# Expert weights split by half pieces during attention, the first expert tile started among the last attention tiles, and row transposes first in the first attention

### What does this kernel compute?

```python
x = x + _L0_xattn_ref(_layernorm(x, axis=-1), ctx_768, ...)
x = x + _L0_ffn_ref(_layernorm(x, axis=-1), ...)
x = x + _L1_xattn_ref(_layernorm(x, axis=-1), ctx_768, mask_BxS2_bf1, ...)
x = x + _L1_ffn_ref(_layernorm(x, axis=-1), L1_ffn_W, L1_ffn_b, L1_ffn_Wg, L1_ffn_bg)

# the experts
gate_scores = jax.nn.softmax(jnp.einsum('bsd,ed->bse', x, Wg) + bg, axis=-1)
topk_scores, topk_idx = jax.lax.top_k(gate_scores, 2)
expert_outputs = jnp.einsum('bsd,eod->bseo', x, W) + b
selected = jnp.take_along_axis(expert_outputs, topk_idx[..., None], axis=2)
output = jnp.sum(selected * topk_scores[..., None], axis=2)
```

### What was edited?

Three things are changed.

1. A weight piece is half as wide (one half of an expert, 128 x 256). Two pieces ride on each of six attention tiles (24 to 29): one goes into the unused right half of the third probability bank, one into the unused right half of the row bank. The last five pieces, the router's among them, go through the score banks in tile 30.
2. Tile 0 of the experts is routed behind attention tile 30. Its first two products (four experts) are issued by TensorE on either side of the probability transposes of attention tile 31, ahead of that tile's output matmuls. The experts' banks are assigned anew for it, and the waits at their start are cut up to fit.
3. In attention zero TensorE transposes the rows of tile t+3 (and a feed-forward weight piece) ahead of the first two groups of probabilities of tile t, and ScalarE copies the rows ahead of those probabilities. The title of the change calls it attention one; the code is the first attention.

The order in which the stages' generators are stepped:

```diff
@@ finish, tensor @@
             steps(a, NT - 2)
             steps(m, 3)
-            steps(a, 2)
+            steps(a, 1)
+            steps(m, 2)
+            steps(a, 1)
             steps(m, 1)
             steps(a)
             steps(m)
@@ finish, scalar @@
             steps(m, 3)
-            steps(a, 3)
+            steps(a, 1)
+            steps(m, 1)
+            steps(a, 2)
             steps(m, 1)
@@ finish, gpsimd @@
-            steps(m, 1)
+            steps(m, 2)
             steps(a, 2)
```

Attention zero:

```diff
@@ attention0, tensor @@
-                    if t.ok():
-                        probs_T(t, 0)
-                        probs_T(t, 1)
                     if new.ok():
                         pe.wait_ge(s_xn, new.of(lambda n: n + 1))
...
                         if piece(t) is not None:
                             fw.transpose(pe, X, piece(t))
+                    if t.ok():
+                        probs_T(t, 0)
+                        probs_T(t, 1)
@@ attention0, scalar @@
-                    if t.ok():
-                        if t.t0 >= 2:
-                            act.wait_ge(s_PV, t.of(lambda n: n - 1))
-                        probs(0)
-                        probs(1)
                     if new.ok():
...
                         act.copy(xnT[new.p][:].rearrange("p k n -> p (k n)"), X[:, 0:D]).then_inc(s_xTe, 1)
-                        if piece(t) is not None:
-                            fw.high(act, X, piece(t))
+                    if t.ok():
+                        if t.t0 >= 2:
+                            act.wait_ge(s_PV, t.of(lambda n: n - 1))
+                        probs(0)
+                        probs(1)
+                    if new.ok() and piece(t) is not None:
+                        fw.high(act, X, piece(t))
```

Attention one:

```diff
@@ attention1 @@
-    W_AT = {NT - 2: range(0, 6), NT - 1: range(6, 9)}
+    W0, NWT = NT - TPB, 6
...
+        def beside(t):
+            return t.t0 - W0 if 0 <= t.t0 - W0 < NWT else None
+
+        behind, spare = R[2][:, D:2 * D], X[:, D:2 * D]
+        rest = [(2 * NWT + i, S[i // 2][:, i % 2 * D:(i % 2 + 1) * D]) for i in range(2 * NE + 1 - 2 * NWT)]
+
+        def filled(n):
+            return min(n - n % 2 + 2, 2 * NE + 1)
@@ tensor, probs_T @@
+                if k == 2 and W0 < t.t0 <= W0 + NWT:
+                    pe.wait_ge(mw.s_l, 2 * (t.t0 - W0) - 1)
+                if k == 2 and beside(t) is not None:
+                    mw.transpose(pe, behind, 2 * beside(t))
@@ tensor, body @@
                 if t.ok():
                     probs_T(t, 2)
+                if t.t0 == W0 + NWT:
+                    pe.wait_ge(s_E, 4 * NT)
+                    for n, bank_ in rest:
+                        mw.transpose(pe, bank_, n)
+                if W0 < t.t0 < W0 + NWT:
+                    pe.wait_ge(mw.s_l, 2 * (t.t0 - W0))
                 if new.ok():
...
+                if beside(t) is not None:
+                    if not new.ok():
+                        pe.wait_ge(s_xl, NT)
+                    mw.transpose(pe, spare, 2 * beside(t) + 1)
+                if new.ok():
                     for k in range(KT):
...
+                if t.t0 == NT - 1:
+                    yield
                 if nxt.ok():
                     scores(nxt, 1)
                     scores(nxt, 2)
                     scores(nxt, 3)
-                for n in weights_at(t)[0:3]:
-                    if n == 0:
-                        pe.wait_ge(s_E, 4 * NT)
-                    mw.transpose(pe, S, n)
...
-                for n in weights_at(t)[3:6]:
-                    mw.transpose(pe, S, n)
@@ scalar, body @@
                     for k in range(3):
                         probs(t, k)
+                if beside(t) is not None:
...
+                    mw.high(act, behind, 2 * beside(t))
+                if t.t0 == W0 + NWT:
+                    for n, bank_ in rest:
+                        act.wait_ge(mw.s_T, filled(n))
+                        mw.high(act, bank_, n)
+                    mw.bias_high(act)
                 if a.ok():
                     exps(a, 0)
...
+                if beside(t) is not None:
+                    mw.high(act, spare, 2 * beside(t) + 1)
                 if a.ok():
                     for g in range(1, 4):
                         exps(a, g)
@@ vector, body @@
                 probs(1)
+                if beside(t) is not None:
+                    dve.wait_ge(mw.s_h, 2 * beside(t) + 1)
                 probs(2)
+                if beside(t) is not None:
...
+                    mw.low(dve, behind, 2 * beside(t))
+                if t.t0 == W0 + NWT:
+                    for n, bank_ in rest:
+                        dve.wait_ge(mw.s_h, filled(n))
+                        mw.low(dve, bank_, n)
+                    mw.bias_low(dve)
                 top(3)
+                if beside(t) is not None:
+                    dve.wait_ge(mw.s_h, 2 * beside(t) + 2)
                 if (t + 3).ok():
                     remainder(t + 3)
+                if beside(t) is not None:
+                    mw.low(dve, spare, 2 * beside(t) + 1)
```

The weights' helper and the experts:

```diff
@@ MoeWeights @@
     def part(self, high, n):
-        if n < NE:
-            return (self.wh if high else self.wl)[:, :, n * D:(n + 1) * D]
+        if n < 2 * NE:
+            return (self.wh if high else self.wl)[:, n % KT, n // KT * D:(n // KT + 1) * D]
...
+    def transpose(self, pe, bank, n):
+        pe.wait_ge(self.s_in[n // NE], 16)
+        if n < 2 * NE:
+            for m in range(2):
+                last = pe.transpose(bank[:, m * P:(m + 1) * P],
+                                    self.raw[:, n // KT, m, n % KT * P:(n % KT + 1) * P], self.ident[:])
@@ moe @@
-        X, T, GL, GT, BO = ps[4:7] + ps[0:1], ps[3], ps[1], ps[2], ps[7]
+        X, T, GL, GT, BO = ps[0:2] + ps[4:6], ps[3], ps[2], ps[6], ps[7]
@@ tensor @@
-                if t.t0 == 0:
-                    pe.wait_ge(mw.s_b, 2)
-                    pe.wait_ge(s_PTe, 3 * NT)
-                    pe.wait_ge(s_y2, NT)
-                if t.ok():
+                if t.ok() and t.t0 != 0:
                     experts(t, 0)
...
                 if t.ok():
-                    experts(t, 1)
+                    if t.t0 != 0:
+                        experts(t, 1)
...
             for t in range(FIRST, LO):
                 body(At(t))
                 yield
+                if t == -1:
+                    pe.wait_ge(s_E1, 4 * NT)
+                    experts(At(0), 0)
+                    yield
+                    experts(At(0), 1)
+                    yield
@@ vector @@
-                    if a.t0 <= 4:
-                        dve.wait_ge(s_x1, a.t0 + 1 if a.t0 < 4 else NT)
+                    if a.t0 < 8:
+                        dve.wait_ge(s_x1, a.t0 + 1)
...
+            dve.wait_ge(s_x1, NT)
             pipeline(dve, body, LO, LAST, LO, HI)
```

More of the change, by code:

```diff
@@ L1229, in attention1 @@
         yb = [place(f"a1_yb{i}", [P, D]) for i in range(2)]
-        def weights_at(t):
-            return W_AT.get(t.t0, ())
+        def beside(t):
[4 more added lines that the diff above has]
+            return min(n - n % 2 + 2, 2 * NE + 1)
         def heads(u):
@@ L1328, in body @@
                     last.then_inc(s_y, 1)
-                for n in weights_at(t)[3:6]:
-                    mw.transpose(pe, S, n)
             for t in range(FIRST, LAST + 1):
-                body(At(t))
+                yield from body(At(t))
                 yield
@@ L1359, in body @@
                         probs(t, k)
+                if beside(t) is not None:
+                    if beside(t) == 0:
+                        act.wait_ge(s_vl, 4 * B)
+                        act.wait_ge(s_S, 4 * W0)
+                    mw.high(act, behind, 2 * beside(t))
[4 more added lines that the diff above has]
+                    mw.bias_high(act)
                 if a.ok():
@@ L1374, in body @@
                         exps(a, g)
[L1375 to L1378, removed]
             def high(b, q):
@@ L1487, in body @@
                 probs(1)
+                if beside(t) is not None:
+                    dve.wait_ge(mw.s_h, 2 * beside(t) + 1)
                 probs(2)
+                if beside(t) is not None:
+                    if beside(t) == 0:
+                        dve.wait_ge(s_y, W0)
+                    mw.low(dve, behind, 2 * beside(t))
[4 more added lines that the diff above has]
+                    mw.bias_low(dve)
                 top(3)
+                if beside(t) is not None:
+                    dve.wait_ge(mw.s_h, 2 * beside(t) + 2)
                 if (t + 3).ok():
                     remainder(t + 3)
+                if beside(t) is not None:
+                    mw.low(dve, spare, 2 * beside(t) + 1)
                 b = t + 4
@@ L1498, in body @@
                                       ALU.subtract, ALU.mult).then_inc(s_xn, 1)
[L1499 to L1502, removed]
                 old, new, done = t + -1, t + 5, t + -2
@@ L1547, in vector @@
                 yield
```

(42 more changed lines are left out.)

### What did one profiled run look like?

How to read it: one execution, slowest core, us unless ns; L and a number is a source line. 1 busy time by engine, 2 the same in 40 slices (tenths; PEclk the granted TensorE clock), 3 DMA queues, 4 the chain that set the end, 5 groups by cost and what they waited for, 6 DMA issues and landing times.

```text
span 1124.9 us, 21027 instructions
## 1 busy us (share of the span) xinstructions
PE 1045.4 (93%) x6538; PEld 887.2 (79%) x6538; DVE 940.4 (84%) x2536; ACT 698.8 (62%) x1831; POOL 482.3 (43%) x543
## 2 busy tenths in 40 slices
PE   7999999998799879787898999999999889999997
PEld 5877787887588656443798999999999877777786
DVE  6798998887776799899566899999998778888885
ACT  2666767765455889577876678778777423333333
POOL 2344445342000578675001356666665434433343
PEclk8999999999899999788798999999999989999999
DMA  9000000000224486699301411011100000000000
GB/s 287 8 2 2 1 1 1 1 2 1 109 116 161 159 284 247 236 356 320 93 1 52 122 50 47 2 48 48 48 1 2 1 1 29 19 19 19 19 19 29
DMA packets 50648, 83.31 MB, mean 74 GB/s; under 512 B 4716, under 2 KB 36288, under 8 KB 50560
## 3 DMA queue, kind: packets, MB, share of 16 engines
q1 hardware_dynamic: 49183, 81.43, 21.2%
q10 hardware_dynamic: 1376, 0.79, 0.3%
HBM read 45.98 MB, written 36.23 MB: 73 GB/s over the span
## 4 chain that ended last, share of the span: by engine, by line
PE 43%; DVE 5%; issue 1%; ACT 1%; DMA 1%; POOL 1%; DVEq 0%; POOLq 0%; ACTq 0%
PE m_ps L2438 13%; PE a_ps L1325 10%; PE a_ps L1268 10%; PE f_ps L2339 5%; PE a_ps L1283 3%; PE m_ps L2466 1%; DMA k_raw<-vw_scratch 1%; PE m_ps L2486 1%; PE a_ps L1302 1%; DVE m_xl L2636 1%; PE m_ps L2475 0%; DVE m_ls L2599 0%; DVE m_g L2623 0%; DVE m_sel L2612 0%; DVE a_mx L1467 0%
## 5 line engine op out<-in xcount | busy, mean ns | idle before, releaser
L1348 ACT ACTIVATE a_U<-a_ps,a_mx 128x80 f32<-128x80 f32 x512 | 125.7, 330 | 27.8 <-DVE a_mx L1467 24.9
L1410 POOL TENSOR_TENSOR a_xrs<-a_xve,mhalf 128x1 f32<-128x1 f32 x32 | 31.7, 989 | 154.6 <-DVE a_xve L1528 154.6
L2543 POOL TENSOR_TENSOR m_half<-m_half 128x512 f32<-128x512 f32 x32 | 41.0, 1282 | 130.0 <-ACT m_half L2503 130.0
L1417 POOL TENSOR_TENSOR a_U<-a_U,a_rc 128x1280 f32<-128x1280 f32 x32 | 74.7, 2334 | 33.7 <-DVE a_rc L1457 33.7
L2510 ACT ACTIVATE m_ex<-m_ls 128x8 f32<-128x8 f32 x32 | 6.7, 209 | 129.2 <-DVE m_ls L2599 129.2
L2438 PE MATMUL m_ps<-m_wh,m_xh 128*128 128x512 f32 x256 | 86.6, 419 | 0.0
L1075 DVE TENSOR_SCALAR a_U<-a_ps 128x320 f32<-128x320 f32 x128 | 59.2, 483 | 28.5 <-PE a_ps L868 20.6
L2186 POOL TENSOR_SCALAR f_sg<-f_sg 128x1024 f32<-128x1024 f32 x24 | 37.0, 1542 | 105.1 <-ACT f_sg L2075 104.6
L2438 PE MATMUL m_ps<-m_wh,m_xl 128*128 128x512 f32 x256 | 80.9, 397 | 0.0
L2438 PE MATMUL m_ps<-m_wl,m_xh 128*128 128x512 f32 x256 | 80.3, 394 | 0.0
L961 PEld LDWEIGHTS a_ps<-vals,a_PT 128*128 128x128 f32 x640 | 76.4, 192 | 2.0 <-issue 0.4
(11 more groups left out here) (270 smaller groups left out, 3329.3 us busy)
## 6 DMA issues: line engine op xcount, KB each, us to landing
up_scratch<-f_ub SPq DMA_DIRECT2D x24, 512.0 KB, 2.9
f_ul<-up_scratch SPq DMA_DIRECT2D x24, 512.0 KB, 5.5
key_scratch<-p_keys SPq DMA_DIRECT2D x8, 640.0 KB, 6.6
vw_scratch<-p_vw SPq DMA_DIRECT2D x16, 320.0 KB, 5.8
k_raw<-key_scratch SPq DMA_DIRECT2D x8, 640.0 KB, 5.4
k_raw<-vw_scratch SPq DMA_DIRECT2D x4, 1280.0 KB, 6.0
h_scratch<-f_hh SPq DMA_DIRECT2D x8, 512.0 KB, 2.7
h_scratch<-f_hl SPq DMA_DIRECT2D x8, 512.0 KB, 3.2
```

Source lines behind the costliest of these rows:

```text
L1348: last = act.activation(U[a.p][:, h * KP:(h + 1) * KP], bank(a, g)[:, (h % 4) * KP:(h % 4 + 1) * KP], ACT.Exp, bias=mx[a.p][:, h:h + 1])
L1417: pool.tensor_tensor(heads(U[a.p]), heads(U[a.p]), rc[a.p][:].unsqueeze(2).broadcast_to([P, H, KP]), ALU.mult).then_inc(s_N, 1)
```

### How fast was the old version?

| what | value |
|---|---|
| median of 3 runs | 1132.56 us (1131.32 to 1134.66) |
| profiled execution, its own time | 1126.59 us |
| its span in the trace | 1124.9 us |
| TensorE matmul, busy share | 93% |
| VectorE, busy share | 84% |
| ScalarE, GpSimd, busy share | 62%, 43% |
| attention zero, 15 to 275 us: TensorE busy, VectorE busy | 247.21 us, 222.72 us |
| attention one, 820 to 850 us: TensorE busy, VectorE busy | 30.00 us, 26.20 us |
| seam, 880 to 902 us: TensorE busy, granted clock | 18.82 us, 0.92 |
| experts, 902 to 960 us: TensorE busy, granted clock | 54.45 us, 0.94 |
| experts, 960 to 1020 us: TensorE busy, granted clock | 59.38 us, 1.00 |

### Faster or slower?

New time over old: 0.9889, so faster.

The changed kernel took 1119.98 us (median of 4 runs, 1117.18 to 1123.39) against 1131.94 us for the kernel before (1129.52 to 1134.66): a ratio of 0.9889, with a 95% interval from 0.9849 to 0.9929. A second measurement gave 1124.54 against 1137.98 us, ratio 0.9889 again (0.9858 to 0.9919). So the change is worth 12 to 13 us, 1.1%: small, but clear of both intervals.

A forecast was written before the change was run, and what follows sets the result against it. The prediction took TensorE to set the pace in attention one, with that breaking at the seam to the experts. 1132.6 - 9 (seam) + 1 (new waits) - 3 (attention zero) = about 1121.5 us, between 1112 and 1130.

The forecast's parts named there:

- 9 us back at the seam between attention one and the experts: Seam from attention one to the experts: 9 us of 12.7 us of idleness and slow work on TensorE return.
- 1 us lost in the attention tiles that carry the weight pieces: Attention one's tiles with weight pieces: 1 us taken off for new waits there.
- 3 us gained in attention zero: Attention zero: rows first removes most of TensorE's 7.4 us of waits for the copied row tile; 3 us counted as gained.
- the discount: Attention zero: only 3 of 7.4 us counted, as VectorE ends the normalised row 0.18 us before TensorE opens its tile.
- The inventory of 8.1 us idle and 4.6 us at low clock, 12.7 us: Seam: TensorE idle about 8.1 us in three waits, plus slow stretches of 1.6 and 3.0 us; 12.7 us together.
- the 3.18 us wait for the output copy: Seam: TensorE stands still 3.18 us for the copy that frees the output bank, then runs slowly.
- the two expert products cover waits: Seam: two whole expert products and a tile's routing give TensorE work to cover the waits; part of the 9 us.
- the 3.19 us for the second expert tile's remainder: Seam: TensorE stands still 3.19 us for the second expert tile's remainder, then runs slowly.
- routing as a serial chain: Seam: some wait stays because routing is still a serial chain, so 9 of 12.7 us return.
- the 0.8 us that the forecast gave them: Attention tiles with half pieces: about 0.8 us a tile more on VectorE, held by its 13% of room.
- The way it could have gone wrong: Early row costs 0.4 us in 32 tiles, exponentials held up 1 us in six, seam returns 8: 1136 us; slower 0.07.

### Why the forecast of the total was right, and two of its terms were not

The forecast was 1121.5 us, from three terms: 9 us back at the seam between attention one and the experts, 1 us lost in the attention tiles that carry the weight pieces, 3 us gained in attention zero. The kernel took 1119.98 us. Both mechanisms were right. By the traces both sizes were off, and the total came out right because the errors went opposite ways: 3.3 us more gained in attention zero, 2.5 us less at the seam. So that it came so close was luck. (The timed run of the seam's part alone, 8.1 us, doesn't show the second error.)

**The main cause.** The change took out TensorE's waits in two places, and by the traces each is worth about half. Attention zero shortened from 242.9 to 236.6 us, because ScalarE copies the transposed rows before two banks of probabilities; the reorder alone took 6.0 us off the kernel (ratio 0.9947). The stretch from attention one's first score to the end shortened from 514.0 to 508.5 us; all of the change but the reorder took 8.1 us off (ratio 0.9929). The product of the two ratios is that of the whole within its interval. How the time divides is less sure than that both count: the 8.1 us may be 6.1 to 10.0 by its interval, and a kernel with the whole change but ScalarE's old order in attention zero, which should have kept the same gain, was only 2.6 us faster than the kernel before (ratio 0.9977, 0.9948 to 1.0006). That difference stays open.

**Attention zero, forecast 3 us, measured about 6.** The mechanism was right: TensorE stood waiting for ScalarE's copy of the row, 7.4 us in all, and this went down to 1.7 us. With ScalarE's order put back and TensorE's new order kept, the waits were 7.1 us and the stage took 242.9 us as before, so the copy's place is needed for the gain. What was mis-sized is the discount: the forecast took more than half of the 7.4 us off for the normalised row, which VectorE finishes only 0.18 us ahead of its new, earlier use. It does end only 0.18 us ahead in the trace after (158.09 and 158.27), and TensorE waits nowhere in that stretch for it. As the code reads, VectorE's row follows score products that TensorE itself issues earlier in the tile, so when TensorE's tile gets shorter, the row comes earlier with it; that this is why the slack stayed the same wasn't tried by itself. What the change did cost is waits for VectorE's clipped scores, up from 1.1 to 3.6 us. The listed waits net to 3.2 us, near the forecast's 3, but they leave short waits out: by the distances between starts, an estimate, the query products lost 8.5 us of delay and the score products gained 1.2 to 2.5.

**The seam, forecast 9 less 1, measured 5.5.** The inventory of 8.1 us idle and 4.6 us at low clock, 12.7 us, was a fair one: after the change 5.7 us idle and about 1.6 us of slow matmuls are left of it. Two items went as forecast: the 3.18 us wait for the output copy in the last attention tile fell to 0.34 us and its slow stretch vanished (a wait of 1.47 us one tile earlier is new), and the two expert products cover waits; issued late, they leave a wait of 3.10 us and a stretch of 511.4 instead of 508.5 us. By the traces the half pieces bring 3.5 us (510.5 with the experts' steps at their old places), the early routing with the products 2.0 us more, where traces with the same code agree within 1.2 us. The term was too large for a wait that was not taken away but moved: the 3.19 us for the second expert tile's remainder came back as 1.69 us at the fourth tile, with the slow matmuls behind it (a product of three pairs took 2.70 us there, 919.01 to 921.71, against 1.47 us at 910.42, and the small matmuls beside it 0.4 us more). The forecast put what stays down to routing as a serial chain. The cause was another: GpSimd's order. The experts' row scales and the sum of the first tile's halves stood in its queue behind attention norms, which waited up to 4.80 us for VectorE; VectorE waited 4.6 us for the row scales and, in the middle of the routing, 0.9 us for the sum. With GpSimd's steps put in VectorE's order, and nothing else, these waits are gone and the stretch took 502.4 us, 6.0 us less than the 508.4 of a second trace of the changed kernel. So the forecast's 9 us were there to be had: 11.6 us from the kernel before.

**The tiles with pieces, forecast 1 us of waits, measured none.** TensorE is busy 45.00 of the 45 us from 835 to 880, VectorE 38.26; its two subtractions of 0.42 us in each of these tiles are the 0.8 us that the forecast gave them. The pieces take their place in the tile (8.87 us between two tiles' first transposes, 868.13 and 877.00, against 8.43 before, 864.00 and 872.43), which is only the transposes' own time, moved from the end.

**The way it could have gone wrong**, a row needed earlier than VectorE has it in all 32 tiles and exponentials held up by the pieces, happened in neither place.

**Why the two profiles alone mislead.** Their spans differ by 3.2 us, not 12, because after attention zero the profiled execution of the changed kernel ran at a granted clock of 0.50 for some 25 us, the one before for some 10 us (39.3 and 32.6 us from the last query product to the first gate product). The change isn't needed for that: with attention zero put back the stretch took 39.0 us, and with the new order but the experts' first products issued late it took 32.5 us. Whether the new order changes how often the long form comes isn't shown.

### What carries over to other kernels?

When the work of two stages is interleaved, give every engine the same interleaving: here GpSimd, though busy only 43% of the time, took the steps in another order than VectorE and held up the routing, and putting its steps in VectorE's order was worth as much by the traces (6.0 us) as the change at that seam (5.5 us). Where one engine has several copies to make, the one that another engine waits for goes first; here this was worth 6 us with no instruction added or removed. Compare two profiles stage by stage, from the same instruction to the same instruction, and check a stage that the change doesn't touch against other executions before explaining it: the untouched stretch from the first gate product to attention one's first score took 318.2 to 324.7 us, a spread as large as either gain.

### What did the runs show of the hardware that had not been expected?

The same instructions in the pauses after attention zero ran at either clock from one trace to another: ten traces without filling had 32.5 to 32.6 us there (three of them, granted clock 0.80 to 0.86 from 275 to 300 us) or 39.0 to 39.5 us (seven, 0.54 to 0.64), and each length came with the old and with the new order in attention zero. In the longer form TensorE falls to its lower level (0.50, 1.2 of 2.4 GHz) among the last attention tiles, behind a pause of 1.49 us (the trace after the change):

```profile
268.09 1.13 PE L956 MATMUL a_ps<-wo,a_oT 128*128 128x256 f32 x4 [1.49 <-ACT a_oT L1017]
269.06 3.32 PE L969 MATMUL a_ps<-vals,a_PT 128*128 128x34 f32 x20
```

In the trace before the same pause leaves it at 1.00:

```profile
271.90 1.13 PE L948 MATMUL a_ps<-wo,a_oT 128*128 128x256 f32 x4 [1.49 <-ACT a_oT L1009]
272.87 2.32 PE L961 MATMUL a_ps<-vals,a_PT 128*128 128x34 f32 x20
```

The Trainium skill, "TensorE: Matmul & The Clock Gate", section "What's actually happening", says of a kernel's first matmuls that the point at which the clock changes varies from run to run of one kernel. The traces show a variation of that kind at a fall in the middle of the kernel, and put the difference at 6.7 us for one stretch (32.6 and 39.3 us); they are of different kernels with the same instructions there, and no kernel was traced in both forms.

Transposes of the identity, whose result is unused, kept the clock at 1.00 through those pauses: 72 of them, 28 in the last four tiles and 20 and 24 in the two pauses behind, took the stretch to 32.4 us, and with the same filling the kernel before took 0.9908 of its time. But filling must not stand ahead of what is waited for: 24 transposes took 4.06 us, in part at the low level, ahead of the maximum over the rows, against 2.78 us for 24 behind it at the high one, and the stretch took 36.2 us.

The Trainium skill, "PSUM — Partial Sum Buffer", section "Engine vs sequencer instructions", calls the queues of ScalarE, VectorE and GpSimd strict FIFO. The seam is a case of it: the sum of the halves had its inputs at 909.93 and began at 914.21, behind norms that waited for VectorE.
